# Norms of the attention's weights in the W_out stage: two weights interleaved, product by product, in the two halves of a bank's partitions

**Profiler page.** The page is one execution under the profiler, slowest core; times in us unless marked ns, Lnnn a source line. Parts: engine busy times, 40 slices in busy tenths (PEclk is TensorE's granted clock), DMA queues, the critical chain, the costliest instruction groups (busy, mean ns, idle before and its releaser), DMA issues. The chain is left out here.

```text
span 3747.3 us, 63573 instructions
## 1 busy us (share of the span) xinstructions
PE 3518.1 (94%) x21834; PEld 2174.0 (58%) x21866; DVE 2852.6 (76%) x3445; ACT 1431.7 (38%) x3683; POOL 1569.6 (42%) x1314
## 2 busy tenths in 40 slices
PE   7999993799999999999998999979999999999997
PEld 6677672233333333333335788867777777777776
DVE  7999887899999999999995565555555655565654
ACT  4887875011111111111113221145555555555554
POOL 1888887565665665666650000012221222212221
PEclk9999996899999999999998999989999999999999
DMA  3455455688888878888876576542332332323321
GB/s 108 176 189 187 164 177 186 162 185 199 190 184 185 192 184 198 187 185 189 186 180 245 199 252 236 211 125 84 91 103 87 98 92 87 100 92 92 100 67 52
DMA packets 278228, 581.69 MB, mean 155 GB/s; under 512 B 44800, under 2 KB 94576, under 8 KB 260784
## 3 DMA queue, kind: packets, MB, share of 16 engines
q1 hardware_dynamic: 224752, 476.69, 46.5%
q10 hardware_dynamic: 48192, 86.01, 7.4%
q0 software_dynamic: 5120, 16.78, 1.1%
HBM read 393.20 MB, written 186.12 MB: 155 GB/s over the span
## 5 line engine op out<-in xcount | busy, mean ns | idle before, releaser
L933 DVE CUSTOM_DVE_ANT_0 sc_state<-sc_state,sc_bx_ps,blocks 128x1024 f32<-128x1024 f32 x1016 | 1286.6, 1339 | 9.2 <-PE sc_bx_ps L866 7.9
L894 PE MATMUL sc_y_ps<-sc_state,sc_c_cols 128*32 128x512 f32 x4088 | 546.2, 606 | 0.6 <-POOL sc_c_cols L836 0.6
L866 PEld LDWEIGHTS sc_bx_ps<-x_rows,b_rows 48*128 48x128 bf16 x2048 | 98.2, 93 | 635.6 <-DVE sc_state L933 383.2
L866 PE MATMUL sc_bx_ps<-x_rows,b_rows 48*128 48x512 bf16 x2048 | 400.8, 388 | 18.6 <-POOL b_rows L828 15.1
L1633 ACT ACTIVATE probs<-at_scores,at_less 128x128 f32<-128x128 f32 x1024 | 362.2, 402 | 83.2 <-DVE at_less L1744 83.2
L965 ACT ACTIVATE sc_gate<-sc_gate_ps 128x512 f32<-128x512 f32 x128 | 76.5, 598 | 730.8 <-PE sc_gate_ps L880 723.0
L820 POOL TENSOR_TENSOR sc_y<-sc_y_raw,sc_dx 128x512 f32<-128x512 f32 x128 | 164.0, 1282 | 402.7 <-ACT sc_y_raw L944 338.3
L328 DVE SCALAR_TENSOR_TENSOR fr_conv<-fr_xr_ps,conv_w,fr_conv 128x508 f32<-128x508 f32 (+2 forms) x384 | 283.6, 742 | 56.4 <-ACT fr_conv L385 46.3
L828 POOL TENSOR_TENSOR b_rows<-b_rows,mask 112x1024 bf16<-112x1024 bf16 x128 | 270.9, 2138 | 115.2 <-DMA b_rows<-bparts 90.4
L1368 POOL TENSOR_TENSOR at_norm<-at_var,powers 128x1 f32<-128x1 f32 x64 | 41.6, 649 | 644.4 <-DVE at_var L1716 644.1
L1377 POOL TENSOR_TENSOR at_skip<-at_skip,at_x 128x512 f32<-128x512 f32 x64 | 81.3, 1270 | 501.2 <-DVE at_skip L1764 501.2
(11 more groups left out here) (292 smaller groups left out, 7421.6 us busy)
## 6 DMA issues: line engine op xcount, KB each, us to landing
x_rows<-xparts SPq DMA_DIRECT2D x384, 256.0 KB, 7.6
xparts<-fr_parts SPq DMA_DIRECT2D x384, 128.0 KB, 1.7
xn<-fr_xn SPq DMA_DIRECT2D x64, 512.0 KB, 2.7
sc_dx<-xn SPq DMA_DIRECT2D x256, 128.0 KB, 9.5
gate<-sc_gate ACTq DMA_DIRECT2D x128, 256.0 KB, 5.6
y<-sc_y ACTq DMA_DIRECT2D x256, 128.0 KB, 5.1
me_y<-y SPq DMA_DIRECT2D x32, 1024.0 KB, 8.5
me_gate<-gate SPq DMA_DIRECT2D x64, 512.0 KB, 5.6
```

The lines of the kernel that those rows point to most:

```text
L866: mm = pe.matmul(bx_ps[g][:, dh * 512:(dh + 1) * 512], b_rows[rows, par, g, t], x_rows[rows, par, g, t * 512:(t + 1) * 512], start=True, s ...
L894: mm = pe.matmul(y_ps[t // 4][rows, :], c_cols[:, at_par, g, t], state[:, t % 2, g, dh * 512:(dh + 1) * 512], start=t % 4 == 0, stop=t % 4 ...
L933: op = nc.vector._custom_dve(bass.dve_ops.TENSOR_ADD_SAT, out=state[:, t % 2, g], in0=over(zero[:], [P, DI]) if n % NTB == 0 and t == 0 el ...
```

**Timings so far.**

| what | value |
|---|---|
| time, median of 3 (lowest to highest) | 3752.69 us (3750.46 to 3753.22) |
| the profiled execution: time, span | 3749.03 us, 3747.3 us |
| mean granted TensorE clock, share of full speed | 0.974 |
| PE (matmuls) busy | 3518.1 us, 94% of the span |
| PEld (weight loads) busy | 2174.0 us, 58% |
| DVE, ACT, POOL busy | 2852.6, 1431.7, 1569.6 us |
| norm products (line 1125) | 40 matmul records, 592 ns median, from 2061.7 to about 2093 us |
| products of W_out (line 1109, one of three lines) | 512 matmul records, 389 ns median, from 1997.8 to 2435.6 us |

**Computes.**

```python
def _dcoef(weight, style):
    return rsqrt(einsum('oi,bi->bo', square(weight), square(style)) + EPS_DM)
...
s1 = styles[:, :H]            # styles: (64, 1024), H = 512
s2 = styles[:, H:]
...
q_dc = _dcoef(q_weight, s1)   # each weight 512 x 512, each result 64 x 512
k_dc = _dcoef(k_weight, s1)
v_dc = _dcoef(v_weight, s1)
w_dc = _dcoef(w_weight, s2)
u_dc = _dcoef(u_weight, s2)
```

**Change tried.** The norms are made in three calls of `norm_products` rather than five, behind the products of steps 1, 3 and 4 of quad 2. A call takes a pair of weights (Wq and Wk, Wv and Ww, then Wu alone) and alternates between them: the first product of one goes to the lower 64 partitions of the bank, the first of the other to the upper 64, then the second of each, and so on. The products are the same, and so are the bank and the half that each weight's sums go to.

```diff
         def norms_of(q, c):
 
-            return [c] if isinstance(q, int) and q == 2 and c < len(attention_weights) else []
+            return [c // 2] if isinstance(q, int) and q == 2 and c in (1, 3, 4) else []
...
+                pair = range(2 * i, min(2 * i + 2, len(attention_weights)))
                 pe.wait_ge(s["style_squared"], 1)
-                pe.wait_ge(s["squared"], i + 1)
-                if i == 4:
+                pe.wait_ge(s["squared"], pair.stop)
+                if i == 2:
                     pe.wait_ge(s["rooted"], 1)
-                place = NB * (i % 2)
                 for c in range(KC):
-                    mm = pe.matmul(norms[i // 2 % 2][place:place + NB, :], style_sq[:, KC * (i >= 3) + c], weight_squares[i][:, c],
-                                   start=c == 0, stop=c == KC - 1)
-                mm.then_inc(s["normed"], 1)
+                    for w in pair:
+                        place = NB * (w % 2)
+                        mm = pe.matmul(norms[i % 2][place:place + NB, :], style_sq[:, KC * (w >= 3) + c], weight_squares[w][:, c], start=c == 0, stop=c == KC - 1)
+                        if c == KC - 1:
+                            mm.then_inc(s["normed"], 1)
```

**Effect.** About level: a run takes 0.23% less time than it did.

The changed kernel took 3741.12 us (median of 7, 3737.92 to 3742.80) beside 3752.69 us of the kernel before (median of 7, 3747.48 to 3753.22). The medians lie 11.6 us apart, a ratio of 0.9969. The ratio on record for all these runs is 0.9977, 8.6 us less, with a 95% interval of 0.9968 to 0.9986, 5.3 to 12.0 us less.

A forecast was written before the change was run, and what follows sets the result against it. The prediction took TensorE to bound the W_out stage. Two pairs of norms at 3.9 us instead of 7.16 save 6.5 us, the fifth weight unchanged, giving 3746.3 us, 0.17% less, with a range of 3743.3 to 3750.5.

The forecast's parts named there:

- TensorE sets the pace there: W_out stage, where norms are made: PE busy for all of 6.90 us, so time taken from PE comes off the end.
- Neighbours in different halves run side by side: Norm products in different column halves overlap: a pair's sixteen records take about the time of eight, 3.58 us.
- The saving of 6.5 us: Norms in the W_out stage: two pairs together save 6.5 us, while the fifth weight costs what it did.
- a pair was given 3.9 us: Norms of two weights: 3.58 us plus perhaps 0.3 for the later half and weight loads, instead of 7.16 us.
- a weight was priced at 3.58 us: One weight's norms before the change: eight matmul records without overlap, 0.45 us each, five weights about 17.9 us.
- the limit of 7.16 us: Cost of two whole weights' norms; a gain beyond 0.2% would need more, 7.5 us.
- The range of 3743.3 to 3750.5 us: Whole kernel time: the range given around the forecast of 3746.3 us, 0.17% less.
- Within 0.2%: Whole kernel time stays within 0.2% of before: chance 0.78, beside 0.18 for faster and 0.04 for slower.
- The other side: W_out stage: alternating loads prevent overlap, switches cost 0.1 us more, ScalarE's later root delays a split; about 3755 us; slower 0.04.

**Why the prediction was right in its mechanism and short in its size.**

**The cause.** The gain is that the products of two weights' norms run at the same time in the two column halves of TensorE's array. In the trace of the changed kernel their records start within 0.01 us of each other, and a pair takes 3.58 us, as a single weight did. The W_out stage, from its first turn to its last, went from 433.5 to 426.2 us. With the two weights of a call alternating in one half, the stage took 432.3 us and the kernel as long as before (ratio 0.9999). With the norms made nine times over in both kernels, eight more sets cost the stage 136.8 us before and 81.5 after the change, so each set costs 6.9 us less in two halves. So 6.1 us (426.2 beside 432.3) to 6.9 us of the 7.3 are the overlap. What is left, 0.4 to 1.2 us, goes with the two calls that are gone, by subtraction alone.

**TensorE sets the pace there: right.** PE was busy for all of 6.90 us in the stretch of a norm, and in the kernel before eight more sets of norms added 136.8 us to the stage, 3.42 us a weight, with nothing hidden.

**Neighbours in different halves run side by side: right.** It was read from the scan, where eight records in four column groups took 1.00 us. The Trainium skill (TensorE: Matmul & The Clock Gate, Part 3: Packing small matmuls, Measured speedup vs the span model) gives about 4 ns of extra span for each further tile. The trace's 0.00 to 0.01 us between the starts agrees, as far as its steps of 0.01 us tell.

**The saving of 6.5 us: mis-sized, 7.3 measured.** Two parts of that sum were off, both to the same side. First, a pair was given 3.9 us, with 0.3 us for a half that starts late and for weight loads in turn; it took 3.58, since the loads of both halves run beside the products. Second, a weight was priced at 3.58 us, from its first record to the next turn. A step with norms took 6.91 us (2061.68 to 2068.59) and one without 3.20, so a weight cost 3.71 us. The missing 0.13 us stands around the records, as these rows of the kernel before show:

```profile
2058.75 0.48 PE L1109 MATMUL me_sums<-me_w_high,me_z_high 128*128 128x512 f32 x1
...
2061.13 0.39 PE L1110 MATMUL me_sums<-me_w_high,me_z_low 128*128 128x512 f32 x1
2061.36 0.39 PE L1111 MATMUL me_sums<-Wout_low,me_z_high 128*128 128x512 f32 x1
...
2065.67 0.47 PE L1109 MATMUL me_sums<-me_w_high,me_z_high 128*128 128x512 f32 x1
```

It is 0.32 us from the last W_out product to the first norm at 2061.68, where products follow 0.23 us apart, and 0.41 us from the `turn` behind the norm, at 2065.26, to the next product, where it is 0.35 us from the `turn` at 2058.40. Both had been counted as the step's own. A pair in the changed kernel costs no more than one weight did, so two pairs save two times 3.71, 7.4 us. So the limit of 7.16 us that the prediction set to any gain was also too low. The Trainium skill (TensorEngine Tiling, Key Properties) says that changing the tiling mode drains TensorE. The 0.09 us of extra spacing ahead of the first norm fits that, though no run here tells a drain from another cause.

**The range of 3743.3 to 3750.5 us: missed at its lower end, since it left too little for spread.** The time was 3741.12 us, 11.6 us below the median of before, and 7.3 of that is the W_out stage. With 7.3 us alone the time would have been 3745.4 us, inside the range. The rest is not shown to be the change's, and the ratio of 0.9977 makes the whole gain 8.6 us, with 7.3 inside its interval of 5.3 to 12.0. In the runs made with the experiments the kernel before had a median of 3749.14 us in 19 executions, 3.6 us lower, and they lay between 3745.62 and 3754.97. A good part of such spread shows in the traces: up to the scan's first product the code is the same in all six kernels profiled, and that stretch took between 674.4 and 679.5 us. The three longest, of 677.2 to 679.5 us, had a granted clock of 0.91, and the three shortest, of 674.4 to 674.9, one of 0.92. That the clock made the difference is not shown. Three executions within 2.8 us of each other had made the time look steadier than it is. "Within 0.2%" was given 0.78, with the limit at 7.5 us, and the stage gained 7.3: so near to it, the spread decided which side the medians fell on.

**The other side (loads that keep the halves apart, and a root that delays a split): did not happen.** Weight loads of both halves start together (2068.97 and 2068.98 us). ScalarE's waits for norms fell from 24.3 to 16.8 us, and PE stayed busy through the stretch.

**Not foreseen: the overlap doesn't need strict alternation.** With one weight's four products standing wholly ahead of the other's, TensorE began the second weight's first product in the other half at 2071.76 us, before the first weight's fourth product at 2072.61. The call took 5.36 us, the stage 429.7 us, so 3.8 of the 7.3 us were there by putting the two weights into one call (overlap in part of the records, and two calls less), and alternation brought the other 3.5 us.

**What to carry to other kernels.**

Where TensorE is the limit and a product fills half of the array's columns, put its neighbour in the queue into the other half, product by product: sixteen records then took as long as eight. Price such a group by the difference between a step with and one without it, so that the spacing at the change of shape is counted. And where a gain is as small as the spread between executions, take its size from the stage in the trace, or multiply the work until it stands clear of the spread.

**What the runs showed of the hardware that was not expected.**

TensorE starts products out of the program's order when they go to another half of the columns. With all four products of one weight (Wq) issued ahead of those of the other (Wk), the last three records of Wq started at 2072.18, 2072.61 and 2073.04 us, while the first of Wk had started at 2071.76. The Trainium skill (TensorE: Matmul & The Clock Gate, Part 3: Packing small matmuls, The mechanism) states that matmuls start and end in strict order of the program. For starts in two column halves this trace shows otherwise, and the measurement decides; the ends of matmuls are modelled in the profile, so it says nothing of them. The overlap began with the fifth of eight records in both calls that were looked at; what sets that distance was not tried.

Two products that alternate between two banks in the same half gain nothing from it: 0.43 us a record, as for one sum.
